# QKV in one projection for all heads, with the high and low parts placed by DMA and two tiles' maxima moved beside the projections

### What does this kernel compute?

```python
n = h * w                                        # 4096 tokens, 128 channels
x_ln = layernorm(transpose(x), ln1_w, ln1_b)
qkv = einsum('bhwc,oc->bohw', x_ln, qkv_w)
q, k, v = split(qkv, 3)                          # 4 heads of 32 channels
scores = einsum('bhdn,bhdm->bhnm', q, k) / sqrt(32)
attn = softmax(scores)
out = einsum('bhnm,bhdm->bhdn', attn, v)
# ... projection, residual, MLP, then the second layer
```

### What was edited?

- One q and one k projection of 128 rows per chunk for all four heads; ACT writes the high part and DVE the low part, each on 128 partitions, into a staging buffer of four chunks.
- SP then places 32-row pieces with `send_parts`, six DMAs of 32 KB for each chunk and head, 192 an image. Head 0's pieces go first (`s_near`), the others behind (`s_far`); those of heads 1 to 3 of the last two chunks go after the first `send_rows`.
- `heads` on PE begins only once all of them have landed.
- The 64 maxima matmuls of tiles 0 and 1 are taken by key chunk: eight of them in each of chunks 2 to 7, the last 16 behind. Tile 1's maxima have a buffer of their own.
- The chunk loop is unrolled, the mean runs two chunks ahead, and the scaling by the reciprocal deviation moves from DVE to POOL.

```diff
-            def project(par, K, which):
-                for h in range(HEADS):
-                    k = h + (HEADS if which == "wk" else 0)
-                    pe.wait_ge(s_q2, K + k + 1)
-                    nc.tensor.matmul(ps[0:96, QK + h, :], w(which)[:, 96 * h:96 * h + 96], xln[:, par, :],
-                                     start=True, stop=True).then_inc(s_qk, 1)
+                def first_max(n):
+                    tile, q, c = FIRST_MAXIMA[n]
+                    bank, at = first_at(n)
+                    pe.wait_ge(s_near[c % STAGED], NEAR * (2 * b + c // STAGED + 1))
...
+                def project(i, which):
+                    n = 0 if which == "wq" else 1
+                    pe.wait_ge(s_xln, L0 + i + 1)
+                    pe.wait_ge(s_q2, 2 * (b * NCH + i) + n + 1)
+                    nc.tensor.matmul(ps[:, QB + n, :], w(which), xln[:, i % 2, :],
+                                     start=True, stop=True).then_inc(s_qk, 1)
...
+                for q in s_far:
+                    pe.wait_ge(q, FAR * (2 * b + 2))
                 heads(pe, attend)
...
+                    if i >= STAGED:
+                        act.wait_ge(s_near[i % STAGED], NEAR * (2 * b + 1))
+                        act.wait_ge(s_far[i % STAGED], FAR * (2 * b + 1))
+                    high_part(i, 0, Q_HIGH)
...
+                def low_part(i, n, high, low):
+                    dve.wait_ge(s_q1, 2 * (b * NCH + i) + n + 1)
+                    nc.vector.scalar_tensor_tensor(out=staged(i, low), in0=ps[:, QB + n, :], scalar=QS, in1=staged(i, high),
+                                                   op0=ALU.mult, op1=ALU.subtract).then_inc(s_q2, 1)
...
+                for i in range(NCH):
+                    pool.wait_ge(s_rstd, L0 + i + 1)
+                    nc.gpsimd.tensor_tensor(z[:, i % 2, :], xc[:, i % 2, :], rstd[:, i % 2, :], ALU.mult).then_inc(s_z, 1)
...
+            def send_parts(c, h, landed):
+                for st, parts in ((kst, (K_HIGH, K_LOW, K_HIGH)), (qst, (Q_HIGH, Q_HIGH, Q_LOW))):
+                    for n, kind in enumerate(parts):
+                        sp.dma_start(st[32 * n:32 * n + 32, h * N + c * TC:h * N + c * TC + TC],
+                                     staged(c, kind)[32 * h:32 * h + 32, :]).then_inc(landed, 16)
...
+                for c in range(NCH):
+                    sp.wait_ge(s_q2, 2 + 2 * (b * NCH + c) + 2)
+                    sp.sem_inc(s_step, 1)
+                    send_parts(c, 0, s_near[c % STAGED])
+                    if c < NCH - 2:
+                        for h in range(1, HEADS):
+                            send_parts(c, h, s_far[c % STAGED])
                 send_rows(0, b * NJ)
+                for c in range(NCH - 2, NCH):
+                    for h in range(1, HEADS):
+                        send_parts(c, h, s_far[c % STAGED])
                 with sp.Fori(1, NJ) as j:
                     send_rows(j, b * NJ + j)
```

More of the change, by code:

```diff
@@ L53 @@
 EPS = 1e-5
+STAGED = 4
+Q_HIGH, Q_LOW, K_HIGH, K_LOW = range(4)
+NEAR, FAR = 6 * 16, 6 * (HEADS - 1) * 16
 QS = 16.0
@@ L81 @@
 RING_FIRST = 2 * TILES + 2
+FIRST_MAXIMA = [(t, q, c) for c in range(NCH) for t in range(2) for q in range(4)]
+FIRST_TURN = 8 * NCH - 4
 RING_IMAGE = RING_FIRST + NJ * len(RING) + 3
@@ L112 @@
         "conv_b", "gn_w", "gn_b", "conv1d_b", "dt_b"]
-WIDTHS = {"mean": 128, "ident": 128, "ones": 32, "wq": 384, "wk": 384, "wv": 128, "proj": 512, "spread": 128, "head_bias": 4,
+WIDTHS = {"mean": 128, "ident": 128, "ones": 32, "wq": 128, "wk": 128, "wv": 128, "proj": 512, "spread": 128, "head_bias": 4,
           "w1": 256, "w2": 256, "vecs": len(VECS), "conv": 9 * 128, "xi": 256, "z": 256, "dt": 128, "bc": 128,
@@ L167, in build @@
         pcur = take([128])[0:96, :]
+        mx1 = take([TILES])
+        stage = take([STAGED, 4 * TC], F16)
         used[0] = at_p
@@ L209, in build @@
         s_qk, s_q1, s_q2, s_v, s_v1 = sems("qk q1 q2 v v1")
+        s_near = sems("near0 near1 near2 near3")
+        s_far = sems("far0 far1 far2 far3")
         s_sm, s_red, s_cneg, s_ct, s_chi, s_clo, s_cdma = sems("sm red cneg ct chi clo cdma")
@@ L229, in build @@
         s_seen, s_step = sems("seen step")
-        MEAN, VAR, QK, VB = 0, 1, 2, 6
+        MEAN, VAR, QB, KBANK, VB = 0, 1, 2, 3, 6
         ST, OB = 0, 6
@@ L296, in v_block, with staged, first_at, maxima_beside @@
             return vst[:, (h * KB + k) * HD:(h * KB + k) * HD + HD]
+        def staged(i, kind):
+            return stage[:, i % STAGED, kind * TC:kind * TC + TC]
+        def first_at(n):
+            at = n + (2 if n >= FIRST_TURN else 0)
+            return RB3[at % 3], at
+        def maxima_beside(i):
+            lo = 8 * (i - 2)
+            return list(range(lo, lo + 8)) if i >= 2 else []
         def head_base(j):
@@ L376, in _ @@
                 mean(0, L0)
+                mean(1, L0 + 1)
                 var(0, L0)
-                def qkv(i, par, more):
-                    K = (b * NCH + i) * 2 * HEADS
-                    if more:
-                        pe.wait_ge(s_x, (b + 1) * 48)
[L383 to L388, removed]
+                def first_max(n):
+                    tile, q, c = FIRST_MAXIMA[n]
+                    bank, at = first_at(n)
+                    pe.wait_ge(s_near[c % STAGED], NEAR * (2 * b + c // STAGED + 1))
+                    if c == 0:
+                        pe.wait_ge(s_near[tile], NEAR * (2 * b + 1))
+                    pe.wait_ge(s_red, b * RING_IMAGE + at + 1)
+                    nc.tensor.matmul(ps[:, bank, :], qst[0:96, tile * TC + 128 * q:tile * TC + 128 * q + 128],
+                                     kst[0:96, c * TC:c * TC + TC], start=True, stop=True).then_inc(s_sm, 1)
@@ new lines, in project, with qkv @@
+                def project(i, which):
[4 more added lines that the diff above has]
+                                     start=True, stop=True).then_inc(s_qk, 1)
+                def qkv(i):
+                    beside = maxima_beside(i)
+                    if i + 1 < NCH:
+                        var((i + 1) % 2, L0 + i + 1)
+                    for n in beside[0:3]:
+                        first_max(n)
+                    project(i, "wq")
+                    for n in beside[3:5]:
+                        first_max(n)
+                    project(i, "wk")
+                    for n in beside[5:7]:
+                        first_max(n)
+                    if i + 2 < NCH:
+                        pe.wait_ge(s_x, (b + 1) * 48)
+                        mean(i + 2, L0 + i + 2)
@@ L389, in qkv @@
                     pe.wait_ge(s_v1, START + b * NCH + i)
                     for t in range(4):
-                        mm = nc.tensor.matmul(ps[:, VB, 128 * t:128 * t + 128], xln[:, par, 128 * t:128 * t + 128],
+                        mm = nc.tensor.matmul(ps[:, VB, 128 * t:128 * t + 128], xln[:, i % 2, 128 * t:128 * t + 128],
                                               w("wv"), start=True, stop=True)
                     mm.then_inc(s_v, 1)
-                chunks(pe, qkv)
+                    for n in beside[7:8]:
+                        first_max(n)
@@ L397, in max_tile @@
+                for i in range(NCH):
+                    qkv(i)
                 def max_tile(j, m, head, bank, free):
@@ L450, in out_project @@
                                      start=True, stop=True).then_inc(s_proj, 1)
-                pe.wait_ge(s_fill, b + 1)
[L453 to L459, removed]
+                for n in range(8 * (NCH - 2), FIRST_TURN):
+                    first_max(n)
+                turn_max(b * NJ, RB3[FIRST_TURN % 3], b * RING_IMAGE + FIRST_TURN + 1)
+                for n in range(FIRST_TURN, 8 * NCH):
+                    first_max(n)
+                pe.wait_ge(s_fill, b + 1)
+                pe.wait_ge(s_q2, 2 + (b + 1) * NCH * 2)
                 pe.wait_ge(s_v1, START + (b + 1) * NCH)
@@ L774, in square, with log_variance, deviation @@
                 nc.scalar.activation(sq[:, par, :], xc[:, par, :], ACT.Square).then_inc(s_sq, 1)
-            def inverse_deviation(par, L):
+            def log_variance(L):
                 act.wait_ge(s_var, L + 1)
                 nc.scalar.activation(lnv[:, :], ps[:, VAR, :], ACT.Ln, bias=vec("eps")).then_inc(s_ln, 1)
+            def deviation(par, L):
                 act.wait_ge(s_ln, START + L + 1)
@@ L793, in _, with high_part, qkv @@
                 square(0, L0)
[L794 to L808, removed]
+                log_variance(L0)
+                deviation(0, L0)
+                square(1, L0 + 1)
+                def high_part(i, n, kind):
+                    act.wait_ge(s_qk, 2 * (b * NCH + i) + n + 1)
+                    nc.scalar.activation(staged(i, kind), ps[:, QB + n, :], ACT.Copy, scale=QS).then_inc(s_q1, 1)
+                def qkv(i):
+                    if i + 1 < NCH:
+                        log_variance(L0 + i + 1)
+                    if i >= STAGED:
```

(61 more changed lines are left out.)

### What does the profiler show before the change?

How to read it: one execution, slowest core, us unless ns; L and a number is a source line. 1 busy time by engine, 2 the same in 40 slices (tenths; PEclk the granted TensorE clock), 3 DMA queues, 4 the chain that set the end, 5 groups by cost and what they waited for, 6 DMA issues and landing times. The chain is left out here.

```text
span 6572.9 us, 109905 instructions
## 1 busy us (share of the span) xinstructions
PE 5901.9 (90%) x30544; PEld 2211.5 (34%) x30544; DVE 4736.9 (72%) x6592; ACT 3535.5 (54%) x4150; POOL 4854.7 (74%) x2377
## 2 busy tenths in 40 slices
PE   8999998787899999878799999987879999998786
PEld 2222222454322222245532222224543222222454
DVE  6777773787777777378677777737877777773786
ACT  4555555454465655545446565654544656565453
POOL 2888886698188888569818888857982888885798
PEclk8999999898799999989889999998988999999898
DMA  0000000000000000000000000000000000000000
GB/s 29 0 0 0 0 0 0 1 0 0 26 0 0 0 0 0 0 1 0 0 26 0 0 0 0 0 0 1 0 5 21 0 0 0 0 0 0 1 0 13
DMA packets 7118, 21.81 MB, mean 3 GB/s; under 512 B 2593, under 2 KB 2721, under 8 KB 6817
## 3 DMA queue, kind: packets, MB, share of 16 engines
q1 hardware_dynamic: 6944, 19.62, 0.8%
HBM read 10.96 MB, written 8.39 MB: 3 GB/s over the span
## 5 line engine op out<-in xcount | busy, mean ns | idle before, releaser
L1041 DVE TENSOR_REDUCE arena<-ps 128x1 f32<-128x512 f32 x4096 | 2655.4, 687 | 823.2 <-PE ps L400 794.8
L820 ACT ACTIVATE arena<-ps 128x1024 f32<-128x1024 f32 x2048 | 2044.7, 1024 | 1275.5 <-PE ps L410 1269.5
L1273 POOL TENSOR_TENSOR arena<-arena 128x1024 f32<-128x1024 f32 x640 | 1507.7, 2356 | 563.3 <-PE ps L428 354.9
L1277 POOL TENSOR_TENSOR arena<-arena 128x1024 f32<-128x1024 f32 x640 | 1509.1, 2358 | 98.0 <-ACT arena L820 57.2
L400 PE MATMUL ps<-arena 96*128 (+1 forms) x4096 | 1494.0, 396 | 31.3 <-DVE arena L1041 26.5
L425 PE MATMUL ps<-arena 128*32 128x512 f32 x8192 | 1492.7, 607 | 21.4 <-POOL arena L1277 20.3
L428 PE MATMUL ps<-arena,cst 128*32 128x512 f32 x2816 | 1475.0, 607 | 0.0
L410 PE MATMUL ps<-arena 98*128 (+1 forms) x4096 | 1218.5, 384 | 124.4 <-ACT arena L820 124.4
L1315 POOL TENSOR_TENSOR arena<-arena 128x1024 f32<-128x1024 f32 x448 | 848.3, 1915 | 196.7 <-DVE ps L1167 190.7
L400 PEld LDWEIGHTS ps<-arena 96*128 (+1 forms) x4096 | 396.4, 97 | 1550.6 <-DVE arena L1041 989.6
L921 ACT ACTIVATE ps<-ps 128x1024 f32<-128x1024 f32 x448 | 431.2, 1006 | 667.5 <-PE ps L622 667.2
(11 more groups left out here) (122 smaller groups left out, 4955.9 us busy)
## 6 DMA issues: line engine op xcount, KB each, us to landing
x<-x_in SPq DMA_DIRECT2D x16, 512.0 KB, 7.8
out<-arena SPq DMA_DIRECT2D x16, 512.0 KB, 7.4
arena<-arena SPq DMA_DIRECT2D x256, 1.0 KB
cst<-consts_in SPq DMA_DIRECT2D x1, 2320.5 KB, 9.0
arena<-raw_in SPq DMA_DIRECT2D x1, 192.0 KB, 9.0
```

Source lines behind the costliest of these rows:

```text
L820: nc.scalar.activation(p32[:, u % NB, :], src, ACT.Exp, scale=SCALE).then_inc(s_p32, 1)
L1041: nc.vector.tensor_reduce(mx[:, m:m + 1], ps[:, bank, :], AX.X, ALU.max).then_inc(s_red, 1)
L1273: nc.gpsimd.tensor_tensor(acc[:, g % 2, :], p32[:, u % NB, :], p32[:, (u + 1) % NB, :], ALU.add).then_inc(s_pair, 1)
L1277: nc.gpsimd.tensor_tensor(acc[:, g % 2, :], acc[:, g % 2, :], p32[:, (u + 2) % NB, :], ALU.add).then_inc(s_acc, 1)
```

### How fast was the old version?

| quantity | value |
|---|---|
| median of 3 runs | 6572.1 us (6569.32 to 6582.32) |
| profiled execution, its own time | 6574.71 us |
| span of the profiled execution | 6572.9 us |
| busy, PE / DVE / ACT / POOL | 90% / 72% / 54% / 74% |
| second image, QKV chunks, 1663.5 to 1740 us: PE / DVE / ACT busy | 75.90 / 51.95 / 54.08 of 76.5 us |
| second image, granted clock there, and from 1740 to 1795 us | 0.98, and 0.60 of full speed |
| DVE reduction of one 128x512 score block | 687 ns |

### What did the forecast say?

SP's DMA issues were to bound the stage before attention: 62 us, about 12 us of tail and 16 us of far issues make 90 us instead of 116, saving 104 us over four images: 6470 us, range 6425 to 6600 us.

### Did it help?

The edit cost 1.4% of the run time.

The kernel became slower: 6666.55 us median (6657.95 to 6671.73, 4 runs) against 6574.2 us (6569.32 to 6582.32, 4 runs). The ratio is 1.014, 95% interval 1.0125 to 1.0156: some 92 us in all, 23 us an image.

A forecast was written before the change was run, and what follows sets the result against it.

The forecast's parts named there:

- The limit: Stage before attention: SP, issuing 24 DMAs a chunk, replaces PE as the limit; the loop starts after 90 us instead of 116.
- the strongest way to slower: Stage before attention: SP's issues cost 0.63 us throughout, loop starts 19 us later, 6650 us; chance of slower 0.25.
- 0.40 us for these: SP's queue before attention: estimated time to issue each small transfer, between 0.35 us alone and 0.70 us in groups.
- the 0.70 us of two back-to-back groups: SP's issue time in the earlier profile, for much larger loads and single-row stores; not taken for the new transfers.
- Its terms: Time before the loop: 156 issues 62 us, tail about 12 us, 36 far issues with landing 16 us.
- break-even: SP's issue time at which the change neither gains nor loses, put near 0.53 us.
- The small terms: Between SP's two issue series: landing, the last maxima, the turn and the rows, about 12 us an image.
- The other parts: Chunks: projections cut from eight matmuls to two, about 44 us less PE; the 64 maxima go mostly beside the chunks.
- The gain that was looked for: Whole kernel: 26 us saved an image, 104 us over four images, to 6470 us; chance of faster 0.70.
- The wait ahead of the loop: Before the attention loop: 36 far issues with landing must finish first, 16 us an image.
- The clock, named as an uncertainty: TensorE: its clock may fall when it works less; counted within the uncertainty, with no size or chance of its own.

### Why was the prediction wrong?

**The main cause.** The 192 small transfers an image cost their issuer, SP, about 0.65 us each, and that series set when the attention loop could start. In the second image 156 issues took 101.74 us and, behind the first row sends, 36 more 22.81 us, and the loop started 137.6 us after the first low part (the first remainder that DVE writes) where it had been 116.1 us. Over the four images the stretch ahead of the loop grew by 89 us, of the 91 us by which the profiled spans differ. With the same bytes in 120 issues instead of 192 the kernel took 6495.25 us instead of 6666.55 us; with half of the 192 issued by ScalarE it took 6530.83 us.

**The limit was named rightly.** The prediction expected SP's issues to take TensorE's place as the limit of the stage, and they did. It also named what came true as the strongest way to slower: 0.63 us an issue, a loop start 135 us after the first low part and 6650 us, against a measured 137.6 us and 6666.55 us. It gave a slower kernel a chance of 0.25.

**The step that failed is the price of an issue.** The prediction took "0.40 us for these", near the 0.35 us of a load issued alone, and set aside the 0.70 us of two back-to-back groups, because those were much larger loads and single-row stores. The measured price was 0.652 us for the 156 issues and 0.634 us for the 36. Its terms came out as 101.7 us instead of 62, and 24.3 us instead of 16 for the 36 issues with landing: 48 us an image too little. Size was the wrong reason to set the 0.70 us aside: transfers of 64 KB took 0.67 us an issue where those of 32 KB took 0.64 us. The prediction had put break-even near 0.53 us an issue, so this one number turned 104 us of gain into 92 us of loss.

**The small terms nearly cancelled.** Landing, the last maxima, the turn and the row sends between the two series took 8.3 us (1792.93 to 1801.18 us), where about 12 were given. The sum left out the 2.5 us from the first low part to the first issue (1688.70 to 1691.19 us) and the 0.8 us from the end of the wait to the first maxima matmul.

**The other parts were right, and hidden.** PE's projections fell from 59.2 to 23.4 us in the second image, and PE was no longer the limit; the prediction had 44 us of PE work leave, and 36 us did, because each projection took 837 ns instead of 608 ns. With SP as slow as this, putting the maxima behind the projections again changed nothing (6666.4 us): they ran while SP was still issuing. With 120 issues the same move cost 55 to 61 us. The gain that was looked for is there once the issues are fewer: with 120 issues and the wait for the other heads' pieces moved to the first work that reads them, the kernel took 6458.12 us.

**The wait ahead of the loop was counted, but is not a need.** The changed kernel waits ahead of the loop for all pieces of all heads, also for the 36 sent last. The first work that reads those is the maxima made beside chunk 6 of head 0. With all 192 issues, moving the wait there and nothing else brought the kernel to 6573.5 us, the time of before.

**The clock, named as an uncertainty, is not the cause.** It fell from 1.00 to 0.74 of full speed in the chunks, from the upper of the two levels (2.4 GHz) to a mix of both (1.2 GHz is the other), where TensorE's maxima matmuls stood 40.9 us in waits for transfers. But SP's issues stood back to back through that stage, with pauses of 0.22 us at most, so a faster TensorE would not have ended them sooner. With 120 issues the clock of that stage was 0.83 and the kernel gained 171 us; no run changed the clock alone.

### What carries over to other kernels?

Count the transfers and not only the bytes: where work is moved onto a DMA queue, multiply the number of issues in a series by the time that one takes in a back-to-back group of the profile, and compare the product with the stage that it is to hide under. Take that price from an issue in a series, not from one alone, and when it is the only number between gain and loss, give the pessimistic one its full weight. A wait for a whole set of transfers belongs ahead of the first work that reads them, and while another limit stands, removing work from a stage can measure as nothing.

### What did the runs show of the hardware that was not expected?

- The issue of an on-chip transfer of 32 rows of 1 KB took 548 ns at least and 591 ns in the median, with some 40 ns more to the next, while a 512 KB load issued alone took 0.35 us. Why the smaller transfer is dearer to issue was not tested.
- Twice the bytes in one transfer cost 5% more issue time and 0.1 to 0.2 us more to landing (2.0 us against 1.8 us, and 1.9 us for the 32 KB transfers of the same run).
- Two engines issuing at once each kept their pace, 592 ns on SP and 613 ns on ScalarE in the median, against 591 ns with SP alone.
